# A recommendation tower on one core: the third chunk of samples gathered and multiplied in strips, its first layer cut into pieces, and repeated TensorE waits dropped

## What was changed

The third chunk (number 2) is gathered like the last: one gather fetches rows for strips of 32 samples, with row numbers computed in `index_last` for both chunks. A fill of its products (32 samples) then needs the groups of its own strip alone, so `grams(2)` runs its first three fills ahead of groups 3 and 4, and its fourth after them. Its products are kept in the memory of `table`, no longer in that of chunk 0, and each chunk stored has a scratch buffer of its own, so that the waits for chunk 0's store and loads are gone. Layer 1 of the third chunk is cut: block 0 ahead of `gram_strip(2)`, block 1 ahead of `gram_strip(3)`, the other two behind it. Some turns stand one step later, and `keep_last(2)` on ScalarE and VectorE stands ahead of the copies of the last groups. In the lookups TensorE waits for `hi_done` and `lo_done` at the first matmul that needs them and for the selection only at the matmuls of the high part. The arrays of row numbers made on the host follow.

```diff
@@ -59,9 +59,10 @@
 
 
     SIZES = [4, 4, 3, 3, 1]
-    LAST_SIZES = [4, 4, 4, 2, 1]
+    STRIP_SIZES = [4, 4, 4, 2, 1]
+    FIRST_STRIPPED = 2
     GROUPS = len(SIZES)
-    assert sum(SIZES) == sum(LAST_SIZES) == NG
+    assert sum(SIZES) == sum(STRIP_SIZES) == NG
     STARTS = [sum(SIZES[:g]) for g in range(GROUPS)]
     LAST = CHUNKS - 1
 
@@ -75,12 +76,12 @@
     def group_size(n):
 
         c, g = turns[n]
-        return (LAST_SIZES if c == LAST else SIZES)[g]
+        return (STRIP_SIZES if c >= FIRST_STRIPPED else SIZES)[g]
 
     def group_start(n):
 
         c, g = turns[n]
-        return sum((LAST_SIZES if c == LAST else SIZES)[:g])
+        return sum((STRIP_SIZES if c >= FIRST_STRIPPED else SIZES)[:g])
 
     def parts(i):
 
@@ -120,9 +121,9 @@
         def sem(name):
             return ctx.enter_context(nc.semaphore(name))
 
-        ids = sb("ids", [P, LAST * NG], int32)
-        ids_own = sb("ids_own", [P, NG], int32)
-        ids_every = sb("ids_every", [P, NG], int32)
+        ids = sb("ids", [P, FIRST_STRIPPED * NG], int32)
+        ids_own = sb("ids_own", [P, CHUNKS - FIRST_STRIPPED, NG], int32)
+        ids_every = sb("ids_every", [P, CHUNKS - FIRST_STRIPPED, NG], int32)
         places = sb("places", [P, NG], int32)
         quarters = sb("quarters", [P, NG], int32)
         strip_no = sb("strip_no", [P, NG])
@@ -135,13 +136,16 @@
         row_id = sb("row_id", [P, KS])
         minus_row_id = sb("minus_row_id", [P, KS])
         select = [sb(f"select{i}", [P, KS, B], fp32r) for i in range(2)]
-        table = sb("table", [P, RAW, KS, D])
+        table_memory = sb("table_memory", [P, max(RAW * KS * D, TWO * PAIR * COLS)])
+        table = table_memory[:, 0:RAW * KS * D].rearrange("p (r k d) -> p r k d", r=RAW, k=KS)
         table_hi = [sb(f"table_hi{i}", [P, KS, D], fp32r) for i in range(2)]
         table_lo = [sb(f"table_lo{i}", [P, KS, D], fp32r) for i in range(2)]
         rows = sb("rows", [P, 2, NG, D])
         feats = sb("feats", [D, B, FEATURES])
         dense = sb("dense", [D, B])
-        products = sb("products", [P // PAIR, 2, TWO, PAIR * COLS])
+        products = sb("products", [P // PAIR, FIRST_STRIPPED, TWO, PAIR * COLS])
+        products_of = [products[:, c, :, :] for c in range(FIRST_STRIPPED)]
+        products_of.append(table_memory[0:P // PAIR, 0:TWO * PAIR * COLS].rearrange("p (g t) -> p g t", t=PAIR * COLS))
         products_last = sb("products_last", [P, FEATURES, COLS])
         zeros = sb("zeros", [P, B], mybir.dt.bfloat16)
         distance = sb("distance", [P, B])
@@ -244,12 +248,12 @@
         def store_half(engine, c, s):
 
             own = FEATURES * s
-            return engine.dma_start(scratch[c % 2, :, :, s * PAIR * COLS:(s + 1) * PAIR * COLS],
-                                    products[own:own + P // STRIPS, c % 2, own:own + FEATURES, :])
+            return engine.dma_start(scratch[c, :, :, s * PAIR * COLS:(s + 1) * PAIR * COLS],
+                                    products_of[c][own:own + P // STRIPS, own:own + FEATURES, :])
 
         def load_block(engine, c, j):
 
-            source = bass.AP(scratch.tensor, ((c % 2) * P // STRIPS * FEATURES + PER_BLOCK * j * (FEATURES + 1) + 1) * P,
+            source = bass.AP(scratch.tensor, (c * P // STRIPS * FEATURES + PER_BLOCK * j * (FEATURES + 1) + 1) * P,
                              [[(FEATURES + 1) * P, SLOTS[j]], [P, SHIFTS], [1, P]])
             return engine.dma_start(pair_rows[0:SLOTS[j] * SHIFTS, c % LAST, j, :], source)
 
@@ -287,7 +291,7 @@
 
             c = turns[n][0]
             first, size = group_start(n), group_size(n)
-            if c < LAST:
+            if c < FIRST_STRIPPED:
                 return engine_copy(feats[:, c * P:(c + 1) * P, first:first + size],
                                    turned[n % 2][:, 0:size, :].rearrange("d f b -> d b f"))
             quarters_of = turned[n % 2][:, 0:size, :].rearrange("d i (q t) -> d t (i q)", q=STRIPS)
@@ -345,9 +349,6 @@
 
             def store_pairs(c):
 
-                if c == 2:
-                    for j in range(BLOCKS):
-                        sp.wait_ge(pairs_in[0][j], 16)
                 sp.wait_ge(kept_act, FILLS * (c + 1))
                 sp.wait_ge(kept_dve, FILLS * (c + 1))
                 for s in range(PAIR):
@@ -390,17 +391,17 @@
                     if c >= 2 and n in STARTS:
 
                         pool.wait_ge(group_turned, index_of[c - 2, STARTS.index(n)] + 1)
-                    if c < LAST:
+                    if c < FIRST_STRIPPED:
                         col = c * NG + n
                         pool.indirect_dma_start(
                             rows[:, c % 2, n, :], None, every_table, bass.IndirectOffsetOnAxis(ids[:, col:col + 1], 0),
                             element_offset=firsts[n] * D).then_inc(gathered[c % 2][n], 16)
                     else:
                         if n == 0:
-                            pool.wait_ge(ids_every_done, 1)
+                            pool.wait_ge(ids_every_done, c - FIRST_STRIPPED + 1)
                         pool.indirect_dma_start(
                             rows[:, c % 2, n, :], None, every_table,
-                            bass.IndirectOffsetOnAxis(ids_every[:, n:n + 1], 0)).then_inc(gathered[c % 2][n], 16)
+                            bass.IndirectOffsetOnAxis(ids_every[:, c - FIRST_STRIPPED, n:n + 1], 0)).then_inc(gathered[c % 2][n], 16)
 
             pool.wait_ge(layer1_done, M1)
             pool.wait_ge(strip_out[STRIPS - 1], 16)
@@ -449,12 +450,9 @@
                 act.wait_ge(group_turned, n + 1)
                 group_to_feats(nc.scalar.copy, n).then_inc(placed_act, 1)
 
-            def keep(c):
-                for n in range(FILLS):
+            def keep(c, fills=range(FILLS)):
+                for n in fills:
                     act.wait_ge(fill_done, FILLS * c + n + 1)
-                    if c == 2 and n == 0:
-
-                        act.wait_ge(pairs_out[0], 16 * PAIR)
                     keep_columns(nc.scalar.copy, c, n, 0).then_inc(kept_act, 1)
 
             def keep_last(strip):
@@ -487,19 +485,20 @@
                     select_last(i + 2)
                 if i == 4:
                     place_dense()
+            keep(0)
             place_group(index_of[2, 1])
-            keep(0)
             keep(1)
+            keep(2, range(FILLS - 1))
             place_group(index_of[2, 3])
-            keep(2)
+            keep(2, [FILLS - 1])
             act.wait_ge(b1_in, 16)
             activate1(0)
             keep_last(0)
             activate1(1)
             place_group(index_of[LAST, 1])
             keep_last(1)
+            keep_last(2)
             place_group(index_of[LAST, 3])
-            keep_last(2)
             keep_last(3)
             act.wait_ge(layer1_done, M1)
             act.wait_ge(strip_out[STRIPS - 2], 16)
@@ -562,15 +561,13 @@
 
                 dve.wait_ge(first_row_step, STRIPS + 4)
                 dve.wait_ge(ids_own_in, 16)
-                nc.vector.tensor_tensor(ids_every[:, :], ids_own[:, :], first_row[:, :],
-                                        ALU.add).then_inc(ids_every_done, 1)
-
-            def keep(c):
-                for n in range(FILLS):
+                for c in range(CHUNKS - FIRST_STRIPPED):
+                    nc.vector.tensor_tensor(ids_every[:, c, :], ids_own[:, c, :], first_row[:, :],
+                                            ALU.add).then_inc(ids_every_done, 1)
+
+            def keep(c, fills=range(FILLS)):
+                for n in fills:
                     dve.wait_ge(fill_done, FILLS * c + n + 1)
-                    if c == 2 and n == 0:
-
-                        dve.wait_ge(pairs_out[0], 16 * PAIR)
                     keep_columns(nc.vector.tensor_copy, c, n, 1).then_inc(kept_dve, 1)
 
             def keep_last(strip):
@@ -618,21 +615,22 @@
             dve.wait_ge(w1d_in, 32)
             nc.vector.tensor_tensor(w1d_sum[:, :], w1d[:, 0, :], w1d[:, 1, :], ALU.add).then_inc(w1_summed, 1)
             keep(0)
+            keep(1)
             place_group(index_of[2, 2])
-            keep(1)
+            keep(2, range(FILLS - 1))
             place_group(index_of[2, 4])
-            keep(2)
+            keep(2, [FILLS - 1])
             dve.wait_ge(b1_in, 16)
             rectify1(0)
             place_group(index_of[LAST, 0])
             finish(0)
             keep_last(0)
             rectify1(1)
-            place_group(index_of[LAST, 2])
             finish(1)
             keep_last(1)
+            place_group(index_of[LAST, 2])
+            keep_last(2)
             place_group(index_of[LAST, 4])
-            keep_last(2)
             keep_last(3)
             for c in range(CHUNKS - 2, CHUNKS):
                 rectify1(c)
@@ -661,10 +659,11 @@
                         copy_hi(i + 1, parts(i + 1)[0])
                     for part, done in ((table_hi, hi_done), (table_lo, lo_done)):
                         for k in ks:
```

(47 more changed lines are left out.)

## The program it belongs to

```python
e = jnp.stack([tbl_0[ids[:, 0]], ..., tbl_25[ids[:, 25]]], axis=1)          # (512, 26, 128)
combined = jnp.concatenate([dense[:, None, :], e], axis=1)                  # (512, 27, 128)
interactions = jnp.einsum('bfd,bgd->bfg', combined, combined)[:, _IU0, _IU1]   # 351 pairs
z = jnp.concatenate([dense, interactions], axis=1)
h = jnp.concatenate([z, dense], axis=1)                                     # 607 columns
h = jnp.maximum(h @ W_top1 + b_top1, 0.0)                                   # 512
h = jnp.maximum(h @ W_top2 + b_top2, 0.0)                                   # 256
y = h @ W_top3                                                              # (512, 1)
```

## Baseline

| | us |
|---|---|
| median of 3 runs | 106.41 (105.47 to 107.56) |
| profiled execution, its own time | 105.55 |
| its span | 103.6 |
| TensorE busy | 94.9 (92%) |
| VectorE busy | 66.9 (65%) |
| ScalarE busy | 56.8 (55%) |
| GpSimd busy | 63.3 (61%) |

### One profiled run, no edit

How to read it: one execution, slowest core, us unless ns; L and a number is a source line. 1 busy time by engine, 2 the same in 40 slices (tenths; PEclk the granted TensorE clock), 3 DMA queues, 4 the chain that set the end, 5 groups by cost and what they waited for, 6 DMA issues and landing times.

```text
span 103.6 us, 2828 instructions
## 1 busy us (share of the span) xinstructions
PE 94.9 (92%) x1069; PEld 78.6 (76%) x1069; DVE 66.9 (65%) x148; ACT 56.8 (55%) x89; POOL 63.3 (61%) x69
## 2 busy tenths in 40 slices
PE   5948999999999999999999999993999999999950
PEld 2326878888888768888888799892998988999930
DVE  4389999799988979797890678642255057411430
ACT  4068496977979997887972765532121133311200
POOL 3877777778777777787777777777777700020000
PEclk9999999999999999999999999999999999999999
DMA  1999899676767857675687523997487520221000
GB/s 26 224 367 391 150 368 263 191 306 153 285 202 223 280 148 274 176 251 201 175 243 244 166 60 76 191 165 180 110 156 158 142 68 20 62 63 30 0 0 1
DMA packets 15314, 17.59 MB, mean 170 GB/s; under 512 B 8916, under 2 KB 10272, under 8 KB 15302
## 3 DMA queue, kind: packets, MB, share of 16 engines
q1 hardware_dynamic: 12681, 13.03, 44.7%
q0 software_dynamic: 1952, 3.95, 13.1%
q10 hardware_dynamic: 669, 0.44, 1.5%
HBM read 15.71 MB, written 1.70 MB: 168 GB/s over the span
## 4 chain that ended last, share of the span: by engine, by line
PE 81%; DMA 5%; DVE 5%; issue 3%; SPq 2%; ACT 1%; DVEq 0%
PE gram L669 34%; PE mlp L749 11%; PE gram L704 10%; PE turned L683 7%; PE gram L766 7%; DMA table<-in_table_rows 5%; PE mlp L650 5%; PE gram L718 4%; PE gram L749 3%; DVE select L524 3%; DVE table_lo L530 1%; ACT table_hi L420 1%; PE turned L749 1%; SPq L327 1%; SPq L324 1%
## 5 line engine op out<-in xcount | busy, mean ns | idle before, releaser
L395 POOL DMA_INDIRECT rows<-in_every_table,ids x45 | 47.7, 1059 | 14.5 <-issue 13.4
L669 PE MATMUL gram<-select,table_hi 128*128 128x512 f32 x88 | 34.5, 401 | 0.0
L669 PE MATMUL gram<-select,table_lo 128*128 128x512 f32 x88 | 33.7, 392 | 0.0
L524 DVE TENSOR_SCALAR select<-ids_rep,row_id 128x512 fp32r<-128x512 int32 x77 | 32.4, 488 | 1.7 <-DMA ids_rep<-in_ids_select 1.7
L669 PEld LDWEIGHTS gram<-select,table_hi 128*128 128x128 f32 x88 | 16.5, 188 | 3.5
L669 PEld LDWEIGHTS gram<-select,table_lo 128*128 128x128 f32 x88 | 16.6, 188 | 3.4
L446 ACT COPY feats<-gram 128x512 f32<-128x512 f32 (+1 forms) x12 | 13.6, 1148 | 9.6 <-PE gram L669 9.6
L401 POOL DMA_INDIRECT rows<-in_every_table,ids_every x15 | 14.2, 944 | 4.6 <-issue 4.6
L530 DVE TENSOR_TENSOR table_lo<-table,mlp 128x1024 fp32r<-128x1024 f32 (+1 forms) x12 | 13.6, 1132 | 4.6 <-PE mlp L650 4.5
L420 ACT CAST table_hi<-table 128x1024 fp32r<-128x1024 f32 (+1 forms) x12 | 12.2, 1017 | 4.2 <-DMA table<-in_table_rows 4.2
L704 PE MATMUL gram<-feats 128*54 128x54 f32 x384 | 10.4, 214 | 1.9 <-issue 1.8
(11 more groups left out here) (55 smaller groups left out, 77.1 us busy)
## 6 DMA issues: line engine op xcount, KB each, us to landing
table<-in_table_rows SPq DMA_DIRECT2D x10, 512.0 KB, 5.5
ids_rep<-in_ids_select SPq DMA_DIRECT2D x11, 256.0 KB, 4.1
pairs_scratch<-products SPq DMA_DIRECT2D x6, 216.0 KB, 3.9
w1p<-in_w_pairs SPq DMA_DIRECT2D x3, 252.0 KB
rows<-in_every_table,ids POOLq DMA_INDIRECT x45, 4.7
table<-in_table_rows SPq DMA_DIRECT2D x2, 256.0 KB, 4.3
w1d<-in_w_dense SPq DMA_DIRECT2D x2, 256.0 KB, 5.9
w<-in_w SPq DMA_DIRECT2D x2, 256.0 KB, 3.3
```

Source lines behind the costliest of these rows:

```text
L395: pool.indirect_dma_start(rows[:, c % 2, n, :], None, every_table, bass.IndirectOffsetOnAxis(ids[:, col:col + 1], 0), element_offset=first ...
L524: nc.vector.tensor_scalar(select[i % 2][:, k, :], ids_rep[:, i % RAW, :], row_id[:, k:k + 1], None, ALU.is_equal).then_inc(select_done, 1)
L669: op = nc.tensor.matmul(looked_up_place(i), part[i % 2][:, k, :], select[i % 2][:, k, :], start=(part is table_hi and k == ks[0] == 0), st ...
```

## A guess before measuring

The prediction took TensorE to bound the kernel where the change acts. It summed +1.1 (tail) - 0.9 (hole) - 0.5 (lookup waits) = -0.3 us, so 106.1 us, range 104.0 to 107.9.

## Measured

Slower: a run takes 1.3% more time than it did.

The changed kernel took 107.11 us (median of 20 runs, 106.23 to 108.15); the kernel before took 106.38 in as many (104.76 to 108.43). The ratio is 1.013 (95% interval 1.011 to 1.016): slower by 1.3%, 1.4 us. The ratio stands above that of the two medians because it leaves disturbed runs out, of which the kernel before had more. The profiled execution of the changed kernel took 107.69 us, its span is 105.9 us (before: 105.55 and 103.6).

A forecast was written before the change was run, and what follows sets the result against it.

The forecast's parts named there:

- the cut adds no work: Tail, layer 1 of chunk 2: two blocks ahead of the last strip open idle time on TensorE, net +1.1 us.
- 1.80 us hole in the products of chunk 2: TensorE idle mid-fill without a semaphore wait, read as lacking instructions; may vanish, stay or move; half taken, -0.9 us.
- the fewer waits in the lookups: Lookups on TensorE: dropped waits hardly set the pace; 3 ns for each of 176 matmuls allowed, -0.5 us.
- the gathers keep their pace: Last gather begins at 81.6, lands by 86.4 at the latest; TensorE could start strip 3 little sooner.
- two allowances of -1.4 us together: The -0.9 us for the hole in chunk 2's products and the -0.5 us for the lookups' dropped waits.

## Review

### Why the prediction was wrong

The kernel became 1.3% slower (1.011 to 1.016), where 106.1 us, a gain of 0.3 us, had been forecast within 104.0 to 107.9. The measured 107.11 us lies in the range; the direction was wrong.

The main cause of the outcome: the first two blocks of layer 1 of chunk 2 were put ahead of the last two strips, while ScalarE, which must activate that layer, issues three loads of the strip before in the same stretch. In the changed kernel TensorE waited 1.17 us for the activation. The cut of layer 1 alone, put into the kernel before, cost 1.6% (0.5 to 2.7%); the whole new order of the tail alone cost 1.9% (0.5 to 3.4%). And with the three loads issued by GpSimd instead of ScalarE, the changed kernel took 0.988 of the kernel before (0.982 to 0.995) instead of 1.013: the wait was gone, and the way from the last strip to the end fell from 14.25 to 12.6 us. The rest of the difference between the two kernels' times is not assigned.

Step by step:

- That the cut adds no work but moves 1.9 us ahead of the last strip, and that ScalarE's 2.46 us of issuing loads then opens about 1.1 us of idle time: right in mechanism. That 1.17 us was measured is in part luck, as two errors cancelled: the loads began 1.1 us after the last strip (92.76 against 91.65) and took 2.36 us, so that ScalarE activated after 3.5 us and not 3.9; but from the start of its activation to the start of layer 2 another 0.5 us passed (95.17 to 95.69), which the sum left out. The term was still too small: the strips and what follows them took 19.45 us instead of 17.13, 2.3 more. Taking off one turn that only moved, 0.44 us, leaves 1.9 us. Of it 1.17 is this wait; about 0.3 us are two new waits for features ahead of strips 2 and 3 (88.03 against the end of layer 1's block at 87.93, and 90.58 where the blocks between would have allowed 90.4), and 0.2 us is layer 2 itself, 1.96 instead of 1.76 us in the chain: by the starts of its matmuls it took 1.80 against 1.76 us, but after the stop its first matmul no longer overlapped the end of those ahead of it. The rest, some 0.2 us, is not assigned.
- That the 1.80 us hole in the products of chunk 2 is a cost which goes when the hole goes, taken at half, -0.9 us: this step failed. The hole did go, but behind it stands another wait. The next work, layer 1 of chunk 0, needs rows that go out to memory and back, and without the hole TensorE reaches it before they land. In the changed kernel it waited 0.7 us for them and some 0.4 us ahead of two groups of products, and the stretch gained 0.44 us (0.88 less the moved turn), not 0.9 and not 1.8. The fewer waits alone in the kernel before removed the hole as well: TensorE then waited 4.04 us in one piece for the rows, and the kernel took 1.032 of its time (1.022 to 1.042).
- That the fewer waits in the lookups save 3 ns each, -0.5 us: wrong, though the reading ahead of it was right. Ten lookups took 2.30 us with and without them. With the old waits put back the changed kernel took 1.017 of the kernel before (1.005 to 1.030), no other than with the fewer. A pace that a pair without waits also shows should have been priced at zero.
- That the gathers keep their pace and set nothing: right. The last one began at 82.0 and landed within 4.8 us, by 86.8 at the latest, and strip 3 began at 90.58.

So two allowances of -1.4 us together, of which the profiled executions bear out 0.4, covered a cost of 1.9 us that had been seen and taken at 1.1. With the measured terms the sum is +1.9 - 0.4 = +1.5 us, near the 1.4 us of the result. Chunk 2 in strips with the old tail took 0.998 of the time (0.988 to 1.008): gathering by strips was near neutral, and the tail decided.

What stays open: why the first pair rows landed at 75.47 in the kernel with only the fewer waits and were in use at 73.03 in the kernel before. Both write and read the same bytes in the same order. What the hole is, is argued and not shown; what the traces hold speaks for instructions that arrive late. It stood at the same place of TensorE's program, 16 records before the end of the same products, with 1.80, 1.54 and 2.07 us in the three kernels that kept TensorE's program up to there, and in none of those that changed it (one of these had 0.74 us of "issue" at another place of the same products). The Trainium skill, in Runtime: NRT & Kernel Launch, section Instruction fetch mechanics, says that instructions come in blocks of 16 KiB over a DMA queue of the sequencer's own, and that the cost of crossing from one block to the next is mostly hidden. The trace agrees with the blocks (9 packets, 0.15 MB on the instruction queue of the kernel before). It also has their times: in the three kernels with the hole a block finished its transfer at 70.93, 71.09 and 71.92, and TensorE went on 1.5 to 1.6 us later, at 72.42, 72.71 and 73.41. The stop of 0.74 us, and two more of 0.26 and 0.27 us inside the products of the last strips, ended 1.3 to 1.4 us after a block. And the block came late where the hole stood: the transfer of the fifth one began when 600 to 605 matmul records had started in the three kernels with the hole, and when 557 had in the changed kernel with the old waits, which has none. If this reading is right, the cost of a block was not hidden here but up to 2.07 us; no run changed the blocks alone.

### What to carry to other kernels

Before moving work forward on the busiest engine, ask which other engine must answer it, and what that engine's queue holds at that time: DMA issues of 0.7 to 0.8 us each on the engine that activates are work on the path. An idle stretch on the busiest engine is a gain only down to the next thing it would wait for, so look up when that lands before taking the stretch into a sum. And if a group without the waits runs at the same pace, the waits are worth nothing.

### What the hardware showed that was not expected

An idle stretch of TensorE can cost more than itself. After 2.07 us without a matmul in the kernel with the cut alone, after 1.89 us in the changed kernel with the old tail, and after 4.04 us in the one with the fewer waits alone, the granted clock fell from 1.00 (2.4 GHz) to 0.50 (1.2 GHz), and 24 matmuls of layer 1 took 4.54, 4.54 and 5.46 us, where they took 2.92 us after 0.30 us of waiting. After the 1.80 us of the kernel before it did not fall; after 1.80 us ahead of the first lookups, in the changed kernel with the old waits, it did.

The first lookups are a matter of the execution. With the same eleven warm-up matmuls ahead of them, the first four took 1.09 us and the next four 1.08 us in the profiled run of the kernel before; in that of the changed kernel (timeline):

```profile
7.86 1.91 PE L668 MATMUL gram<-select,table_hi 128*128 128x512 f32 x4
9.56 1.47 PE L668 MATMUL gram<-select,table_lo 128*128 128x512 f32 x4
```

The page shows the upper level of the clock there, but the record that it rests on begins only at 10.38 us in this execution, and at 4.76 in that of the kernel before. The matmuls last as long as they would at the lower level, and the warm-up took 4.88 us instead of 4.29. In the changed kernel with the old waits the clock's record covers the same stretch, shows the lower level, and the first four lookups take the same 1.91 us (timeline, then the table by stage):

```profile
8.22 1.91 PE L667 MATMUL gram<-select,table_hi 128*128 128x512 f32 x4
9.00:11.00 2.00, 2.00 (x6) 1.54 (x5) 2.00 (x5) 1.78 (x3) 1.39 (x3) 0.50 0.92 341
```

The run of the changed kernel with GpSimd's loads, which has the same program there, reached the end of its first turn of chunk 2 at 57.69, 1.1 us earlier. The Trainium skill, in TensorE: Matmul & The Clock Gate, section Wait — 56ns, not 53.3ns?, gives 426.7 ns from start to start for 512 columns while the array is cold, and 215.7 ns warm. The slow rows agree with the first, at about 0.43 us each; the fast ones of this kernel came every 0.23 us, and that number is the one to reckon with here.
